# Graph layer over sorted scores: column scores ahead of XW, XW between the turns of the first adjacency rows, late adjacency rows loaded whole

**Profiler page.** How to read it: one execution, slowest core, us unless ns; L and a number is a source line. 1 busy time by engine, 2 the same in 40 slices (tenths; PEclk the granted TensorE clock), 3 DMA queues, 4 the chain that set the end, 5 groups by cost and what they waited for, 6 DMA issues and landing times.

```text
span 323.8 us, 6184 instructions
## 1 busy us (share of the span) xinstructions
PE 306.2 (95%) x2235; PEld 223.2 (69%) x2237; DVE 219.3 (68%) x326; ACT 185.4 (57%) x286; POOL 104.7 (32%) x111
## 2 busy tenths in 40 slices
PE   8999978773999998999999999999999999999996
PEld 4899965571633432566666666467777779999996
DVE  5779989950353469999999983799999887010101
ACT  1639987253621166999999951179999776000000
POOL 2010012237246567855888633435400000000000
PEclk9999999996999999999999999999999999999999
DMA  8999899999999757439989985100343366430112
GB/s 252 409 408 420 331 400 404 310 303 378 393 413 367 256 198 271 165 118 358 318 305 321 371 275 184 35 10 17 120 133 130 128 186 211 142 120 0 34 35 64
DMA packets 29611, 75.22 MB, mean 232 GB/s; under 512 B 6506, under 2 KB 13068, under 8 KB 28428
## 3 DMA queue, kind: packets, MB, share of 16 engines
q1 hardware_dynamic: 19588, 56.19, 47.7%
q0 software_dynamic: 9728, 18.37, 16.5%
q10 hardware_dynamic: 264, 0.26, 0.2%
HBM read 71.89 MB, written 19.15 MB: 281 GB/s over the span
## 4 chain that ended last, share of the span: by engine, by line
PE 87%; DMA 5%; DVE 4%; ACT 2%; issue 1%; DVEq 0%; POOLq 0%; ACTq 0%
PE ps L618 33%; PE ps L650 18%; PE ps L630 18%; PE ps L432 6%; PE ps L561 5%; DMA ring<-adj_t,slot_idx 2%; DMA adj_t<-den_now 2%; PE ps L449 2%; DVE big L1025 2%; ACT big L690 1%; PE ps L503 1%; PE ps L496 1%; PE ps L442 1%; PE ps L520 1%; PE ps L476 1%
## 5 line engine op out<-in xcount | busy, mean ns | idle before, releaser
L618 PE MATMUL ps<-ring,den_now 128*128 128x512 f32 x256 | 121.4, 606 | 8.1 <-DMA ring<-adj_t,slot_idx 6.2
L1025 DVE SCALAR_TENSOR_TENSOR big<-big,goes_on,ps 128x1024 f32 x64 | 81.7, 1277 | 45.1 <-PE ps L618 44.6
L394 POOL DMA_INDIRECT ring<-adj_t,slot_idx x64 | 76.6, 1197 | 71.1 <-PE ps L618 44.6
L618 PEld LDWEIGHTS ps<-ring,den_now 128*128 128x128 f32 x256 | 44.9, 192 | 55.4 <-issue 52.7
L630 PEld LDWEIGHTS ps<-table,big 128*128 128x128 f32 x512 | 61.7, 192 | 12.9 <-issue 12.7
L630 PE MATMUL ps<-table,big 128*128 128x128 f32 x512 | 62.2, 275 | 0.0
L650 PEld LDWEIGHTS ps<-row_bc,big 128*128 128x128 f32 x512 | 59.3, 192 | 2.9 <-issue 2.9
L650 PE MATMUL ps<-row_bc,big 128*128 128x128 f32 x512 | 60.6, 275 | 0.0
L768 ACT ACTIVATE den_now<-reg_w,slot_np,slot_gp 128x128 f32 x64 | 30.5, 487 | 27.9 <-PE ps L618 21.9
L782 ACT ACTIVATE reg_sq<-big 128x1024 f32<-128x1024 f32 x32 | 33.5, 1048 | 17.2 <-DVE big L1025 12.2
L1036 DVE SCALAR_TENSOR_TENSOR reg_n<-row_bc,w_inv,big 128x1024 f32<-128x1024 f32 x32 | 41.0, 1283 | 1.6
(11 more groups left out here) (185 smaller groups left out, 171.2 us busy)
## 6 DMA issues: line engine op xcount, KB each, us to landing
adj_t<-big SPq DMA_DIRECT2D x16, 1024.0 KB, 11.7
big<-adj_t SPq DMA_DIRECT2D x32, 512.0 KB, 4.8
big<-in_adj SPq DMA_DIRECT2D x12, 1024.0 KB, 13.7
ring<-in_adj SPq DMA_DIRECT2D x4, 1024.0 KB, 19.3
reg_w<-in_x SPq DMA_DIRECT2D x2, 512.0 KB, 4.6
ring<-adj_t,slot_idx POOLq DMA_INDIRECT x64, 5.5
xw_dram<-table SPq DMA_DIRECT2D x1, 1024.0 KB, 14.9
row_bc<-s_line_dram SPq DMA_DIRECT2D x1, 1024.0 KB, 17.7
```

The lines of the kernel that those rows point to most:

```text
L394: nc.gpsimd.indirect_dma_start(out=half_slots[k], out_offset=None, in_=adj_t[h], in_offset=bass.IndirectOffsetOnAxis(ap=slot_idx[:, s:s + ...
L618: nc.tensor.matmul(ps[:, b + c, :], den_now[:, k, :], half_slots[k][:, c * CH:(c + 1) * CH], start=True, stop=True).then_inc(num_done, 1)
L1025: V.scalar_tensor_tensor(out=part, in0=part, scalar=goes_on[:, s:s + 1], in1=ps[:, b:b + HC, :].rearrange("p b n -> p (b n)"), op0=ALU.mul ...
```

**Starting point.**

| what | before |
|---|---|
| time, median of 3 runs | 325.36 us (324.57 to 325.79) |
| the profiled execution's own time | 325.61 us |
| its span | 323.8 us |
| granted TensorE clock, mean | 0.989 |
| TensorE busy | 306.2 us (95%) |
| VectorE busy | 219.3 us (68%) |
| ScalarE busy | 185.4 us (57%) |
| GpSimd busy | 104.7 us (32%) |
| chain that ended last | TensorE 87%, DMA 5%, VectorE 4%, ScalarE 2% |
| moved by DMA | 75.22 MB, mean 232 GB/s |

**Task.**

```
h   = relu(layernorm(x))                       # x: 2048 x 128
XW  = h @ W                                    # W: 128 x 128
s_col = XW @ a[0, :128];  s_row = XW @ a[0, 128:]
Z1  = leaky_relu(s_row[:, None] + s_col[None, :], 0.01)
den = exp(Z1)                                  # 2048 x 2048
num = adj @ den                                # adj: 2048 x 2048, float32
att = where(num != 0, den / num, 0)
out = x + adj @ (att @ XW)
```

**Patch.** Six things are changed together.

- ScalarE makes std first, and x is scaled by rstd as it is normalised, so that h is final before XW. h lies in a part of `big`, three-dimensional.
- The column scores are made directly, each four row tiles at a time, by one matmul of the broadcast column `W a` with h; the scores per node (`c_nat`) are 16 transposes of single rows of it.
- XW comes in six groups, between turns 1 to 3; ScalarE evicts them, the row scores with them.
- The counting matmuls stand behind turns 2 to 8, and the order of exponentials and turns follows that. Before the loop 12 turns are made rather than 14: turn 9 replaces warming matmuls, turns 10 and 11 stand where 12 and 13 stood, and 12 to 15 stand in the loop at steps 1, 4, 6 and 8.
- The four late row blocks are loaded in whole rows into buffers that come free late (`late_rows`), not as 128 columns for each tile of `big`. Their loads stand later in the queue. XW is stored earlier.
- Two products of VectorE (`carry_w`, upper half, and `pick_node`, lower half) move to GpSimd. The second half's carries stand at steps 9 to 15 rather than 3 to 10, its pieces are stored from step 10 on, every second step.

```diff
-    COUNTS_AFTER = {3: (0,), 4: (1,), 5: (2,), 6: (3,), 7: (4, 5), 8: (6,), 9: (7, 8), 10: (9, 10),
-                    11: (11, 12, 13, 14, 15)}
-    EXPS_AFTER = 9
+    COUNTS_AFTER = {2: (0, 1), 3: (2,), 4: (3, 4), 5: (5,), 6: (6, 7), 7: (8, 9), 8: (10, 11, 12, 13, 14, 15)}
+    EXPS_AFTER = 7
-    H1_TURN = {0: T - 2, 1: T - 1}
-    ROW_EXP_AT = 13
-    H1_CARRIES = {3 + k: (2 * k, 2 * k + 1) for k in range(T // 2)}
-    H1_CARRIES_AT = 11
+    H1_TURN = {1: T - 4, 4: T - 3, 6: T - 2, 8: T - 1}
+    ROW_EXP_AT = 14
+    H1_CARRIES = {9 + k: range(T * k // 7, T * (k + 1) // 7) for k in range(7)}
+    H1_CARRIES_AT = 16
+        late_rows = [row_bc[:, :], table.rearrange("p t f -> p (t f)"), reg_sq[:, :], row_bc[:, :]]
...
 sync engine (DMA issues)
-                    sp.dma_start(big[:, :, r * P:(r + 1) * P], rows.rearrange("p (t k) -> p t k", k=P)).then_inc(
-                        ld_late[r % RING], 16)
+                    sp.dma_start(late_rows[r % RING], rows).then_inc(ld_late[r % RING], 16)
...
-            for r in range(T - RING, T):
-                load_row(r)
...
+            sp.wait_ge(xw_sb, XW_BANKS)
+            sp.dma_start(xw_dram.rearrange("(p t) f -> p t f", t=T), table[:, :, :]).then_inc(xw_stored, 16)
+            sp.wait_ge(pick_s_done, 1)
+            load_row(T - 4)
             sp.wait_ge(w_stored, 16)
             sp.wait_ge(node_done, 1)
             sp.dma_start(w_bc[:, N // 2:N], w_line_dram[:, N // 2:N].broadcast_to((P, N // 2))).then_inc(w_loaded, 16)
+            sp.wait_ge(xw_stored, 16)
+            load_row(T - 3)
+            sp.wait_ge(num_done, 1)
+            load_row(T - 2)
+            sp.wait_ge(adj_turned, (T - 3) * C)
+            load_row(T - 1)
             sp.wait_ge(s_stored, 16)
+            sp.wait_ge(adj_turned, T * C)
             sp.dma_start(row_bc[:, :], s_line_dram.broadcast_to((P, N))).then_inc(row_loaded, 16)
...
-                sp.wait_ge(num_done, (3 * k + 4) * HC)
+                sp.wait_ge(num_done, (2 * k + 10) * HC)
...
 TensorE
+            for g, sem_sb, n in ((0, h_sb, 1), (2, act_h_sb, 1), (1, h_sb, 2), (3, act_h_sb, 2)):
+                pe.wait_ge(sem_sb, n)
+                nc.tensor.matmul(ps[:, g, :], w_aug[:, FO:FO + 1].broadcast_to((P, P)), h_t[:, g * G:(g + 1) * G, :],
+                                 start=True, stop=True).then_inc(col_done, 1)
...
-            for c in range(C):
-                spread(c_nat, c, (c + 2) % C, col_done)
-            for g in range(2, C):
-                turn_group(1, g)
-            turn_adj(2)
...
-            turn_adj(3)
...
-            for r in range(4, T - RING):
+            for r in range(2, T - 7):
                 turn_adj(r)
                 for t in COUNTS_AFTER[r]:
                     count_later(t)
+                if r == 2:
+                    xw_group(2)
+                    xw_group(3)
+                if r == 3:
+                    xw_group(4)
+                    xw_group(5)
...
-            keep_warm(2, 7)
+            keep_warm(2, 10)
+            pe.wait_ge(shift_ok, 2)
             pe.wait_ge(bound_in_ok, 1)
             nc.tensor.matmul(ps[:, 1, 0:T], ones[:], bound_in, start=True, stop=True).then_inc(bound_done, 1)
-            keep_warm(2, 8)
+            turn_adj(T - 7)
...
-            turn_adj(T - 4)
+            turn_adj(T - 6)
             pe.wait_ge(carry_sb_ok, 1)
...
-            turn_adj(T - 3)
+            turn_adj(T - 5)
             pe.wait_ge(w_line_ok, 1)
```

More of the change, by code:

```diff
@@ L42, in build_gnn @@
     FA = FO + 2
-    COL_C, COL_S = FO, FO + 1
     R = P - 2
@@ L122, in build_gnn @@
         reg_n = sb("reg_n", [P, N])
-        table = sb("table", [P, T, FA])
+        table = sb("table", [P, T, FO])
         half_slots = [ring[:, k // 2, k % 2 * H:(k % 2 + 1) * H] for k in range(HALF_RING)]
@@ L136, in build_gnn @@
             "p (t k n) -> p t k n", k=WSORT, n=S)
-        pick_row = row_bc[:, N // 4:3 * N // 4].bitcast(BF16).rearrange("p (t r) -> p t r", r=P)
+        late_rows = [row_bc[:, :], table.rearrange("p t f -> p (t f)"), reg_sq[:, :], row_bc[:, :]]
+        pick_row = row_bc[:, 0:N // 2].bitcast(BF16).rearrange("p (t r) -> p t r", r=P)
         w_bc = reg_w
-        h_t = reg_sq
+        h_t = big[:, :, H - P:H]
         compared = [v[:, k * H:(k + 1) * H].bitcast(BF16) for v in (reg_w, reg_sq) for k in range(2)]
@@ L168, in build_gnn @@
         prow = sb("prow", [P, 1])
+        prow_row = sb("prow_row", [P, 1])
         row_flag = sb("row_flag", [P, 4])
@@ L206, in build_gnn @@
         w_line = reg_n[0:T, N - P:N]
-        s_line = row_bc[0:T, 0:P]
+        s_line = den_now[0:T, 3, :]
         in_step = den_now[:, 0:2, :].rearrange("p a b -> p (a b)").bitcast(BF16).rearrange("p (a b) -> p a b", b=S)
@@ L224, in build_gnn @@
         PAD = T // 2
-        carry_sb = [den_now[:, 6:8, :].rearrange("p a b -> p (a b)"), reg_sq[:, 0:Q]]
+        carry_sb = [den_now[:, 6:8, :].rearrange("p a b -> p (a b)"), table.rearrange("p t f -> p (t f)")[:, T * FO - Q:T * FO]]
         att_sum = row_bc[:, :].rearrange("p (t f) -> p t f", f=P)
@@ L366, in _ @@
             pool.wait_ge(w_part_ok, 4)
+            pool.wait_ge(exps_ok, 2)
+            pool.wait_ge(member_ok, 1)
+            nc.gpsimd.tensor_tensor(carry_w[:, :, T:2 * T], member_ext[:, :, 0:T],
+                                    p_nat[:].unsqueeze(2).broadcast_to((P, T, T)), ALU.mult).then_inc(p_weights_ok, 1)
             pool.wait_ge(hit_ok, 1)
@@ L371, in _ @@
                                         ALU.mult).then_inc(sort_in_ok, 1)
+            pool.wait_ge(pick_ok, 1)
+            nc.gpsimd.tensor_tensor(pick_node[:, :, 0:S], in_step, tile_skip[:].unsqueeze(2).broadcast_to((P, T, S)),
+                                    ALU.mult).then_inc(pick_tile_ok, 1)
             pool.wait_ge(lo_hot_ok, 1)
             nc.gpsimd.tensor_tensor(node_in[:, 0, :, :], wide[:, 0:T, :],
-                                    prow[:].unsqueeze(2).broadcast_to((P, T, T)), ALU.mult).then_inc(node_in_ok, 1)
+                                    prow_row[:].unsqueeze(2).broadcast_to((P, T, T)), ALU.mult).then_inc(node_in_ok, 1)
             nc.gpsimd.tensor_tensor(node_in[:, 1, :, :], wide[:, 0:T, :],
-                                    iota_tile[:].unsqueeze(2).broadcast_to((P, T, T)), ALU.mult).then_inc(node_in_ok, 1)
+                                    iota_step[:, 0:T].unsqueeze(2).broadcast_to((P, T, T)), ALU.mult).then_inc(node_in_ok, 1)
             def gather_xw(J):
                 nc.gpsimd.indirect_dma_start(
-                    out=table[:, J, 0:FO], out_offset=None, in_=xw_dram,
+                    out=table[:, J, :], out_offset=None, in_=xw_dram,
                     in_offset=bass.IndirectOffsetOnAxis(ap=node_sorted[:, J:J + 1], axis=0)).then_inc(xw_gathered[J // 2], 16)
@@ L405, in _ @@
                     pool.wait_ge(xw_stored, 16)
+                    pool.wait_ge(adj_turned, (T - 2) * C)
                     pool.wait_ge(node_sorted_ok, 1)
@@ L430, in turn_group @@
                     else:
-                        tile = big[:, t, r * P:(r + 1) * P]
+                        tile = late_rows[r % RING][:, t * P:(t + 1) * P]
                     last = nc.tensor.transpose(ps[:, C + g, k * P:(k + 1) * P], tile, ident[:])
@@ L441, in keep_warm @@
                 for _ in range(n):
-                    nc.tensor.matmul(ps[:, bank, :], zeros[:, 0:P], zeros[:], start=True, stop=True)
+                    nc.tensor.matmul(ps[:, bank, 0:2 * P], zeros[:, 0:P], zeros[:, 0:2 * P], start=True, stop=True)
             def keep_warm_tiled(n):
@@ L453, in _ @@
             pe.wait_ge(zeros_ok, 2)
-            keep_warm(3, 4)
+            keep_warm(3, 8)
             keep_warm_tiled(8)
@@ L461, in _ @@
             nc.tensor.transpose(ps[:, 1, 0:2], a_in, ident[0:2, 0:2]).then_inc(w_turned, 1)
-            keep_warm(3, 7)
+            keep_warm(3, 14)
             turn_adj(0)
@@ L479, in _, with xw_group @@
             pe.wait_ge(wa_sb, 1)
[L480 to L499, removed]
+            for g, sem_sb, n in ((0, h_sb, 1), (2, act_h_sb, 1), (1, h_sb, 2), (3, act_h_sb, 2)):
+                pe.wait_ge(sem_sb, n)
+                nc.tensor.matmul(ps[:, g, :], w_aug[:, FO:FO + 1].broadcast_to((P, P)), h_t[:, g * G:(g + 1) * G, :],
+                                 start=True, stop=True).then_inc(col_done, 1)
+            for g, sem_sb, n in ((0, col_sb, 1), (2, act_col_sb, 1), (1, col_sb, 2), (3, act_col_sb, 2)):
+                pe.wait_ge(sem_sb, n)
+                for t in range(g * G, (g + 1) * G):
+                    last = nc.tensor.transpose(ps[:, 2 if g else 0, t:t + 1], col_bc[0:1, t * P:(t + 1) * P],
+                                               ident[0:1, 0:1])
+                last.then_inc(c_turned, 1)
+            def xw_group(b):
+                if b == 1:
+                    pe.wait_ge(nat_ok, 2)
+                if b >= 3:
+                    pe.wait_ge(xw_sb, b - 2)
```

(137 more changed lines are left out.)

23 lines of the change are left out of this document (7 added, 16 removed).

**Effect.** New time over old: 1.0027, so close to no change.

The changed kernel takes 326.07 us (median of 20 runs, 324.93 to 327.09) against 325.12 us (median of 20, 323.9 to 325.88) for the kernel before in the same session: ratio 1.0027, 95% interval 1.0016 to 1.0038. The change gains nothing: the kernel is about 0.9 us slower.

The account below looks back on a forecast made before the run. TensorE was taken to bound the kernel once the slot loop has begun, a serial chain from scores to first gather ahead of it. 325.4 - 12.2 + 3.7 - 1.0 = 315.9 us; predicted 316, 8 times in 10 between 311 and 321.

Parts of the forecast that it names:

- Counting was to start: Ahead of the slot loop: counting on VectorE starts at about 18.6 us, 4.8 sooner, and ends 5 to 6 us sooner.
- The carries' store and the first gather: Ahead of the first step: with late loads later and in whole rows, 7.55 and 7.89 us become about 3 and 5.
- the first step was forecast for 65.5 us: Start of the slot loop: first step at about 65.5 instead of 77.75 us, a gain of 12.2 us.
- Two added turns: Within the loop: four turns instead of two, 2.04 us each at worst and 1.8 later, 3.7 us given back.
- 1 us was to come back in the first steps: First step, 3.75 us where the next took 1.72: with less idleness ahead, perhaps half the difference, 1 us, returns.
- The strongest rival: Four loop turns: late rows land late, TensorE stands still 3 to 4 us at each, about 328 us; slower given 0.04.

**Why the prediction was wrong.**

It said 316 us (311 to 321) and 0.92 for faster; measured were 326.07 against 325.12 us, ratio 1.0027 (1.0016 to 1.0038).

**The main cause.** The first step of the loop was held by the DMA engines' queue, and the change brought the chain of counting to that queue sooner without shortening it. The first gather waits for two things: the carries' store, and the eight stores of 1 MB of the turned matrix that it reads. Those eight were issued from 38.7 us, kept the engines full at 400 GB/s up to 60 us, and the last of them landed at 62.7 us. So the carries' store, issued at 56.1 instead of 61.2 us, landed only at 63.4 (7.33 us as against 7.55). The first gather then met XW's store and the late row loads, which the change had placed beside it, and took 9.60 us instead of 7.89. The first step started at 74.1, 3.6 us sooner than before, though all else that it needs was there at 66.7 us, and two more turns within the loop took 3.5 us back.

Four measurements carry this. With two idle compares ahead of the ranks, so that the carries' store went out 3.9 us later, the kernel took 325.98 us, no more than the changed kernel: the lead of the counting is worth nothing there. With the late row loads held until the first step had run, the same bytes in another order, it took 323.02 us (ratio to the kernel before 0.9944), and the gather 5.33 us. With two late row loads cut to a sixteenth it took 321.49 us. With half of the bytes of the eight stores left out the engines were idle from 51 to 57 us, the first gather went out 3.5 us sooner, the first step started at 67.1 us, the second waited for its own gather until 72.0, and the kernel took 323.22 us.

**Step by step.**

- Counting was to start at 18.6 us and to end 5 to 6 us sooner. It started at 18.32 and ended 6.3 us sooner (the working took a comparison at 45.5 us for the last, which was over at 47.4). Right, and a little more; XW did fit beside it.
- The carries' store and the first gather were to fall from 7.55 and 7.89 us to about 3 and 5. This is the step that failed: they took 7.33 and 9.60, so that 7.4 us of the forecast gain became a loss of 1.5. I had put both durations down to the column-shaped late loads. For the kernel before that was true: with two of those loads cut there, the first step started at 70.4 instead of 77.75 us. But I took the queue to be empty without them. The eight stores of the first half at 400 GB/s are 21 us, from 38.7 to 60, and the store that I had moved up to 56 falls inside; and they are what the gather reads, so that it could not go out before the last of them had landed, at 62.7 us. For the gather, I saw the late loads leave the stretch of 46 to 69 us and didn't see that two of them, and XW's store, came to lie at 59 to 66, beside it.
- So the first step was forecast for 65.5 us and came at 74.1: 8.6 us of the 10 by which the forecast time was missed.
- Two added turns were to cost 3.7 us. In the chain they take 1.75 us each, 3.5; and with 24 of the 32 transposes of two turns left out, 0.11 us each, the kernel was 2.6 us faster (323.79 us). Right: a turn in a stretch that TensorE bounds is paid whole, within that run's interval of 1.8 to 3.3 us.
- 1 us was to come back in the first steps, with less idleness of TensorE ahead of them. The two first steps took 5.38 us against 5.47: the engine had again stood idle, from 66 to 74 us, and the granted clock was 0.50, 1.2 GHz, when it began. Wrong, and for the same reason: the wait was still there. It is the second missed term, 0.9 us. Where the wait was gone, in the kernel before with two late loads cut and in the changed one with half of the stores left out, the first step took 1.96 us at a granted clock of 1.00, instead of 3.75.
- What is left, about 1 us, is lost further on. The traces place 0.65 us of it between the first product and the step near 200 us; no run shows why.
- The strongest rival was that the late rows would miss their turns and leave TensorE idle at each, for 328 us. It did not occur: the four turns at 79.49, 86.55, 91.73 and 96.91 us follow the steps ahead of them without a gap. The late rows did harm, but earlier, by holding the gather.

The Trainium skill, page "DMA: Bandwidth & Descriptors", section "Queues, rings and completion order", says that the write which reports a DMA as complete lands only after every earlier write of the same DMA engine, across its queues. This case agrees: the carries' 128 KB, issued by ScalarE's queue behind 8 MB of SyncE's, landed 7.33 us later at 63.4 us, and still near 63.6 us when issued a microsecond sooner, each time behind the last of those stores (62.7 us); with half of their bytes left out the gather, out at 60.9 us, no longer waited for it. Stores that merely share busy engines could look the same, and no run tells the two apart. The Trainium skill, page "Trainium Kernel Development and Optimization", section "Key Constraints", says that DMAs issued by SyncE, ScalarE and GpSimd all run on the same 16 DMA engines and interleave. By that rule a gather of GpSimd's shares the engines with SyncE's row loads, and the gather's 9.60 us with them beside it against 5.33 us without agree.

**What to carry to other kernels.**

Before a serial chain that ends in a DMA is shortened, add up the bytes that are asked for ahead of its end and divide by the rate of the windows there, and look for everything else that the next transfer waits for. If that sum ends at the same place as the chain, the lead is spent in the queue (here 3.9 us of the 5.1 could be given back at no cost in time). When a load leaves one stretch, look at what it comes to lie beside; a transfer that is needed first should be issued first, and big ones that have slack held behind it (here 2.7 us for the order alone). Work moved from a waiting stretch into a bound one is paid in full, so it has to be set against what the stretch ahead really gives.

**What the runs showed of the hardware that I had not expected.**

- A DMA's time to landing can be mostly backlog. The same 128 KB store took 7.33 us issued at 56.1 and 8.51 issued at 55.1, landing at 63.4 and 63.6 us. Issued at 60.1, with the counting delayed, it took at most 5.1, and issued at 56.4 with half of the backlog left out at most 4.4. Read such a duration by its end, not by its length.
- Gathers issued one after the other can fare very differently. With half of the stores left out, the first, issued at 60.9 us, landed in 5.9 us; the second, issued 2.2 us later and behind a row load of 1 MB issued at 62.7, took 8.7 and held the second step for 2.9 us. Freeing the first gather alone therefore gave 7.0 us at the first step and only 2.9 us in the kernel's time.
